# Taking a chunk's sums, its own product and its norm at other places in the order of work of a graph convolution

**Profiler page.** One profiled execution on the slowest core, in us unless ns is written; L12 is line 12 of the kernel. 1 busy time (PEld: TensorE's weight loads), 2 busy tenths in 40 slices (PEclk: granted clock), 3 DMA queues, 4 the chain that ended last, 5 costly groups with the idle time before them and its releaser, 6 DMA issues.

```text
span 2534.3 us, 25622 instructions
## 1 busy us (share of the span) xinstructions
PE 2015.3 (80%) x6702; PEld 1120.9 (44%) x6702; DVE 1453.7 (57%) x3379; ACT 1488.3 (59%) x2720; POOL 1488.3 (59%) x1574
## 2 busy tenths in 40 slices
PE   3357888798887888787874888878888888878888
PEld 3234444444444444444432444444444444444444
DVE  9746666666666666566652554544454544545444
ACT  8556666566666666566643555555554555545554
POOL 0266666656566666556616666666656666665662
PEclk9978999899898999899996998988998988889989
DMA  9976777767676777667726676667767666766663
GB/s 229 292 238 193 206 213 208 207 180 207 188 206 190 209 205 207 182 192 209 204 75 206 213 218 203 200 211 223 216 201 219 217 205 208 213 211 197 213 212 112
DMA packets 195465, 515.61 MB, mean 203 GB/s; under 512 B 44311, under 2 KB 45998, under 8 KB 195324
## 3 DMA queue, kind: packets, MB, share of 16 engines
q0 software_dynamic: 125120, 411.69, 55.2%
q1 hardware_dynamic: 67376, 101.91, 13.3%
q10 hardware_dynamic: 2828, 0.44, 0.1%
HBM read 473.08 MB, written 40.84 MB: 203 GB/s over the span
## 4 chain that ended last, share of the span: by engine, by line
PE 67%; issue 16%; ACT 7%; DVE 4%; another core or an unknown queue 3%; DMA 1%; POOL 1%; SPq 1%; ACTq 0%; DVEq 0%
PE ps L1093 30%; PE ps L1230 16%; PE ps L1223 8%; PE ps L1221 8%; PE ps L1088 4%; DVE low L918 2%; ACT high L597 2%; ACT ps L597 1%; ACT hots_full L549 1%; ACT arena L536 1%; ACT arena L555 1%; PE ps L1166 1%; PE ps L1164 1%; POOL arena L494 1%
## 5 line engine op out<-in xcount | busy, mean ns | idle before, releaser
L494 POOL DMA_INDIRECT arena<-table,idx_all x1564 | 1483.9, 949 | 946.0 <-issue 498.4
L918 DVE SCALAR_TENSOR_TENSOR low<-arena,ps 128x512 fp32r<-128x512 f32 x517 | 386.0, 747 | 388.3 <-issue 192.4
L922 DVE TENSOR_TENSOR low<-arena,ps 128x512 fp32r<-128x512 f32 x517 | 346.9, 684 | 450.4 <-issue 293.9
L1221 PE MATMUL ps<-high,hots 128*128 128x512 f32 x1034 | 580.9, 562 | 10.2 <-issue 9.3
L1230 PE MATMUL ps<-arena,hots_full 128*128 128x512 f32 x1060 | 556.1, 607 | 3.4 <-issue 3.3
L597 ACT ACTIVATE high<-arena 128x512 fp32r<-128x512 f32 x517 | 369.4, 715 | 104.2 <-PE ps L1230 31.5
L1223 PE MATMUL ps<-low,hots 128*128 128x512 f32 x1034 | 413.7, 400 | 6.7 <-issue 6.7
L1093 PE MATMUL ps<-arena 128*128 128x512 f32 x424 | 260.1, 770 | 176.6 <-issue 175.8
L598 ACT CAST high<-arena 128x512 fp32r<-128x512 f32 x517 | 319.0, 617 | 137.4 <-remote 58.7
L597 ACT ACTIVATE ps<-arena 128x512 fp32r<-128x512 f32 x517 | 353.7, 684 | 27.9 <-DMA arena<-table,idx_all 24.5
L892 DVE TENSOR_SCALAR hots<-iota_f,loc_all 128x128 fp32r<-128x128 f32 x1034 | 262.0, 298 | 130.0 <-issue 82.7
(11 more groups left out here) (133 smaller groups left out, 1362.4 us busy)
## 6 DMA issues: line engine op xcount, KB each, us to landing
arena<-table SPq DMA_DIRECT2D x106, 256.0 KB
arena<-table,idx_all POOLq DMA_INDIRECT x1564
table<-arena SPq DMA_DIRECT2D x53, 256.0 KB
arena<-in_x_dram SPq DMA_DIRECT2D x53, 256.0 KB
out_dram<-arena SPq DMA_DIRECT2D x53, 256.0 KB
table<-arena SPq DMA_DIRECT2D x10, 1120.0 KB
arena<-in_x_dram SPq DMA_DIRECT2D x9, 1120.0 KB
w_all<-in_L_gnn_W_dram SPq DMA_DIRECT2D x2, 1024.0 KB
```

The costliest lines, as they stand in the source:

```text
L494: nc.gpsimd.indirect_dma_start(out=rows[u][:, c, 0:RW if L == 0 else D], out_offset=None, in_=table[L][:, :], in_offset=bass.IndirectOffse ...
L918: nc.vector.scalar_tensor_tensor(out=low[a], in0=rows[u][:, c, 0:D], scalar=rows[u][:, c, D:D + 1], in1=high_ps[s % NB][:, :], op0=ALU.mul ...
L922: nc.vector.tensor_tensor(low[a], rows[u][:, c, 0:D], high_ps[s % NB][:, :], ALU.subtract).then_inc(s_low, 1)
L1221: nc.tensor.matmul(tx_ps[u][:, :], hot, high[a], start=c == 0, stop=False)
```

**Old kernel.**

| what | value |
|---|---|
| time, median of 3 | 2525.19 us (2521.36 to 2550.51) |
| profiled execution | 2536.26 us, span 2534.3 us |
| TensorE matmuls busy | 2015.3 us, 80% |
| VectorE busy | 1453.7 us, 57% |
| ScalarE busy | 1488.3 us, 59% |
| GpSimd busy (issuing gathers) | 1488.3 us, 59% |
| chain that ended last | TensorE 67%, issue 16%, ScalarE 7%, VectorE 4% |
| one high part, first layer | 684 ns into PSUM and 715 ns into SBUF |
| one low part, first layer | 747 ns |
| mean granted clock of TensorE | 0.912 |

**Task.**

```python
# x: 6250 x 512, E = 100000 edges src -> dst, sorted by dst; all weights 512 x 512
h = maximum(layernorm(x), 0)
norm = -dinv[src] * dinv[dst]                       # dinv = 1/sqrt(degree), 0 where none
def conv(x, W0, W1, b):
    tx = segment_sum(x[src] * norm[:, None], dst)   # the sums
    return x @ W0 + tx @ W1 + b                     # own product + product of the sums
h = conv(h, W1_0, W1_1, b1)
h = layer_norm(h) * gamma + beta
h = where(h >= 0, h, 0.01 * h)
out = x + conv(h, W2_0, W2_1, b2)
```

**Patch.** It alters the order of the steps on three engines and nothing that they compute. ScalarE takes the sums of chunk i - 1 behind the second high part of chunk i (before: the sixth), copies their transpose behind the fourth (before: the eighth), and takes the root for the norm of chunk i - 1 behind the ninth (before: that of chunk i - 2 behind the fourth). VectorE makes the statistics and norm of chunk i - 1 late in chunk i (before: those of chunk i - 2, earlier in it). TensorE transposes the sums behind slot 3, has the own product right behind that (before: behind slot 13), and the product of the sums behind slot 5 (before: slot 7).

```diff
 # ScalarE, a chunk
-                    highs(0, 4)
-                    if L == 0 and i >= 2:
-                        take_std(i - 2)
-                    highs(4, 5)
+                    highs(0, 1)
                     if L == 0 and i >= 2:
                         make_sloped(i - 2, u)
-                    highs(5, 6)
-                    copy_own(L, i, u)
+                    highs(1, 2)
                     if i >= 1:
                         take_tx(L, i - 1, 1 - u)
-                    highs(6, 8)
+                    copy_own(L, i, u)
+                    highs(2, 4)
                     if i >= 1:
                         copy_txT(L, i - 1)
-                    highs(8, NS)
+                    highs(4, 9)
+                    if L == 0 and i >= 1:
+                        take_std(i - 1)
+                    highs(9, NS)
 # VectorE, a chunk
-                    lows(0, 4)
-                    factor_hots(L, i, u, h, (4, 5))
-                    if i >= 2:
-                        if L == 0:
-                            epi = conv_stats(i - 2, u)
-                        else:
-                            finish2(i - 2, u, h - 1)
-                    lows(4, 5)
-                    if L == 0 and i >= 2:
-                        norm1(i - 2, u, epi)
-                    lows(5, 6)
-                    factor_hots(L, i, u, h, (8,))
+                    lows(0, 2)
                     if L == 0 and i >= 2:
                         finish1(i - 2, u)
+                    lows(2, 4)
+                    factor_hots(L, i, u, h, (4, 5))
+                    hots_of(L, i, 10, SLOTS)
                     if more and (L or i):
 
                         dve.wait_ge(s_slot, summed(L, i - 1, SLOTS))
                     next_hots(0, 3)
+                    lows(4, 6)
+                    factor_hots(L, i, u, h, (8,))
+                    next_hots(3, 7)
                     lows(6, 7)
-                    next_hots(3, 5)
+                    next_hots(7, 10)
                     lows(7, 8)
-                    factor_hots(L, i, u, h, (11, 13))
-                    next_hots(5, 10)
+                    factor_hots(L, i, u, h, (11,))
+                    if i >= 1:
+                        if L == 0:
+                            epi = conv_stats(i - 1, 1 - u)
+                        else:
+                            finish2(i - 1, 1 - u, (i - 1) // 2)
                     lows(8, 9)
+                    factor_hots(L, i, u, h, (13,))
                     if i <= NC - 3:
                         nc.vector.tensor_scalar(hotx_of(u), iota_f[:, :], col(loc_next, i), None,
                                                 ALU.is_equal).then_inc(s_hotx, 1)
+                    if L == 0 and i >= 1:
+                        norm1(i - 1, 1 - u, epi)
                     lows(9, 10)
-                    next_hots(10, SLOTS)
 # TensorE, a chunk
-                    slots(i, u, h, 0, 5)
+                    slots(i, u, h, 0, 4)
                     if i >= 1:
                         transpose_tx(L, i - 1)
-                    slots(i, u, h, 5, 8)
+                    dense_own(L, i, u)
+                    slots(i, u, h, 4, 6)
                     if i >= 1:
                         dense_tx(L, i - 1, 1 - u)
-                    slots(i, u, h, 8, 11)
+                    slots(i, u, h, 6, 11)
                     if i <= NC - 2:
                         transpose_own(L, i + 1, 1 - u, h + u)
-                    slots(i, u, h, 11, 14)
-                    if i < NC - 1:
-                        dense_own(L, i, u)
-                    slots(i, u, h, 14, SLOTS)
+                    slots(i, u, h, 11, SLOTS)
                     if i <= NC - 3:
                         next_first(L, i, u)
                     elif i == NC - 2:
                         close(u)
                     else:
                         carried(L, u)
-                        dense_own(L, i, u)
```

More of the change, by code:

```diff
@@ L653, in highs @@
                         make_high(L, i, u, h, splits_of(i)[a0:a1])
-                    highs(0, 4)
-                    if L == 0 and i >= 2:
-                        take_std(i - 2)
-                    highs(4, 5)
+                    highs(0, 1)
                     if L == 0 and i >= 2:
                         make_sloped(i - 2, u)
-                    highs(5, 6)
-                    copy_own(L, i, u)
+                    highs(1, 2)
                     if i >= 1:
                         take_tx(L, i - 1, 1 - u)
-                    highs(6, 8)
+                    copy_own(L, i, u)
+                    highs(2, 4)
                     if i >= 1:
                         copy_txT(L, i - 1)
-                    highs(8, NS)
+                    highs(4, 9)
+                    if L == 0 and i >= 1:
+                        take_std(i - 1)
+                    highs(9, NS)
                 chunks_of(act_step)
                 if L == 0:
-                    take_std(NC - 2)
                     make_sloped(NC - 2, 1)
@@ L1060, in dve_step @@
                                                 ALU.is_equal).then_inc(s_hotx, 1)
+                    if L == 0 and i >= 1:
+                        norm1(i - 1, 1 - u, epi)
                     lows(9, 10)
-                    next_hots(10, SLOTS)
                 if L:
                     dve.wait_ge(s_slot, summed(L, -1, SLOTS))
-                hots_of(L, 0, 0, SLOTS)
+                hots_of(L, 0, 0, 10)
                 chunks_of(dve_step)
[L1069 to L1074, removed]
+                if L == 0:
+                    finish1(NC - 2, 1)
+                    norm1(NC - 1, 0, conv_stats(NC - 1, 0))
+                    finish1(NC - 1, 0)
+                else:
+                    finish2(NC - 1, 0, (NC - 1) // 2)
             with dve.If(bad > 0):
```

**Forecast.** The prediction took TensorE, standing still behind ScalarE, as the engine that the chain follows. Net gains of 53 x 0.5 + 53 x 0.9, about 75 us, gave 2450 us, 8 in 10 between 2370 and 2565.

**Effect.** New time over old: 1.1234, so slower.

| | before | after |
|---|---|---|
| time, median of 10 runs each on one chip | 2530.11 us (2508.27 to 2550.51) | 2840.47 us (2819.55 to 2847.75) |
| ratio, 95% interval | | 1.1234 (1.1192 to 1.1275) |
| span of the profiled execution | 2534.3 us | 2838.0 us |
| TensorE matmuls busy | 2015.3 us, 80% | 2146.6 us, 76% |
| VectorE, ScalarE busy | 57%, 59% | 50%, 53% |

The changed kernel is 12% slower. Both layers lose: a chunk takes 25.6 us instead of 22.3 in the first and 24.6 instead of 22.2 in the second (distances between the products that close chunks, L1166, averaged over a layer behind its first ten chunks). That is 53 x (3.3 + 2.4) = 302 us of the 310 that the medians show.

What follows compares the result with a forecast made beforehand.

Steps and rivals of the forecast that it cites:

- the old waits would go: TensorE's waits for transpose (first layer) and product of the sums (second): mostly gone or covered, about or up to 2 us a chunk.
- slots 2 and 3 come some 2 us late: Start of every chunk: ScalarE has two high parts ready, not six; sums and own copy 1.3 us, each further part 1.2.
- waits for the copy of the transposed sums whose release could not be named: Second layer: TensorE waits 7.69 us for this copy; the moved own product covers 3.43 us of each wait, up to 2 a chunk.
- The sum of the forecast: Both layers, gains less losses: 53 x 0.5 + 53 x 0.9, about 75 us saved.
- shorter waits keep the clock: Second layer, TensorE: shorter waits keep the clock, part of a net gain counted as 1 us a chunk.
- the norm in the next chunk costs little: First layer, VectorE: statistics and norm stand before the last two low parts, leaving a gain of about 0.5 us a chunk.
- The way to the other side: Second-layer release stays uncovered, late slots add to it: 106 x 0.5 us more, 2580 us; slower by over 2% given 0.23.

**Why the prediction was wrong.**

The forecast was 2450 us and faster; the kernel took 2840.47 us, 12.3% more than before. The main cause: the change lets ScalarE reach the end of a chunk with only two high parts of the next one in hand, and in the same step moves the own product away from there, after which TensorE's mark (the semaphore) that the chunk is summed reaches ScalarE 3.9 us after the trace's end of the last product; this distance is called the delay. ScalarE can make no high part while it waits for that mark, so TensorE stops for 5.3 us a chunk. With the own product put back alone the delay fell to 0.58 and 0.14 us (medians of the two layers) and the loss from 12.3% to 2.7%. With the sums taken behind the fourth high part instead of the second, the delay stayed at 3.8 to 4.1 us but the loss was 3.8%. With both put back it was 1.0%.

- **That the old waits would go** was right. The waits for the transpose and for the product of the sums, 37.7 and 61.8 us in the 400 us windows of before, are not among TensorE's waits in the changed kernel. A stop of 5.3 us a chunk stands in their place.
- **That slots 2 and 3 come some 2 us late** is the step that failed. It counted taking the sums, the own copy and one high part from the moment when TensorE closes the chunk. These steps were sized well. In the changed kernel, at the chunk that TensorE closes at 1007.98, from the taking of the sums at 1011.83 to TensorE's next matmul at 1014.28 are 2.45 us, of which slots 0 and 1, whose high parts are ready, cover one. But they start 3.85 us later than was assumed (1007.98 to 1011.83): the delay was put at nothing, without a reason. The wait is 5.33 us, not 2. With the own product put back, a chunk with a short delay has a wait of 1.68 us there, and that kernel was still 2.7% slower than before.
- **What the delay hangs on.** In the second layer of before the sums were taken 0.14 us after the closing product, and the forecast left that as it was. But the change also moves the own product, on which this mostly hangs: without it ahead of the chunk's end the median delay was 2.9 us or more in every kernel that was run; with it, it was 0.1 to 0.7 us in most layers, but not in all (with both put back, 3.3 us in the first layer). Late marks were in the trace of before as well, as the waits for the copy of the transposed sums whose release could not be named (65.2 us of ScalarE's idle time in 400 us was put down to "remote"). There the transposes end at 1913.26 by the trace, their mark was raised at 1919.00, and the copy starts right behind it:

```profile
1912.66 0.60 PE L1088 MATMUL ps<-ident,arena 128*128 128x128 f32 x4
...
1919.02 0.58 ACT L630 COPY arena<-ps 128x512 f32<-128x512 f32 x1 [5.84 <-remote]
```

The change did cover those waits, as forecast, and met the delay at another mark, ahead of which ScalarE has more to do.
- **The sum of the forecast** does not follow from its own terms. It names about 2 us a chunk won and some 2 us a chunk lost, which leaves nothing but what the clock gives back, and yet counts 0.5 us a chunk won in the first layer and 0.9 in the second (where the text ahead of the sum has 1). By these terms a time near that of before was to be expected, not 75 us less.
- **That shorter waits keep the clock** failed with the size of the wait. The granted clock is 1.00 (2.4 GHz) up to 1011, two microseconds into the stop, and 0.50 (1.2 GHz) from 1012 to 1018. Slot 3 starts at 1015.50, at ScalarE's pace; from there to the end of the product of the sums at 1026.48 are 11.0 us. The same work with the durations that the chain of the kernel before has at the full clock (slot 3, the transposes, the own product, slots 4 and 5), and with the 3.60 us that the product of the sums takes here, already at the full clock, is 2 x 0.23 + 0.44 + 3.43 + 2 x 0.86 + 3.60 = 9.7 us. So the lower clock adds some 1.3 us to the 5.3 us of waiting in this chunk. By the Trainium skill, "TensorE: Matmul & The Clock Gate", Part 1, the clock has just these two levels and an idle TensorE loses the upper one; the trace agrees.
- **That the norm in the next chunk costs little** is not contradicted: with own product and sums put back and the norm left there, the loss is 1.0%. What the norm has of that was not measured by itself.
- **The way to the other side** that was named (waits that can't be named, added to the late slots) had the right sign and under a fifth of the size: 2580 us was given, 55 us more than before, and 2840 came, 310 us more. It rested on the old waits staying, and they went.

The Trainium skill, "Perfetto Trace Analysis", section "Tensor Engine Instruction (MATMUL, LD_WEIGHTS)", says that the end of a matmul in a trace is an estimate, and that the mark goes out only when PSUM has acknowledged the data. The traces agree that the two differ: 0.14 us in one order of work, 3.85 us in another. Why they differ by so much is not settled; the marks are held back and then let go together, and SyncE is slow at the same time (last section). Leaving the low products out left the delay at 3.91 us in the second layer, and cutting the gathers to a quarter of their bytes left it at 4.09 us.

**What to carry to other kernels.**

When a step is moved ahead of another engine's mark, look how long after the trace's end of the producer the consumers really start, in this kernel and at this place in the order; it is not a constant of the pair. An engine that both waits for that mark and feeds the producer should do its feeding first, as the producer runs only as long as the parts in hand last: here two slots lasted 1 us, against 3.9 us of delay. Of two moves made together, each may be nearly harmless alone: 2.7% and 3.8% with one or the other put back, 12.3% with both made.

**What the runs showed of the hardware.**

- TensorE's marks can come late by microseconds. An own product, which is eight float32 matmuls, ahead of the chunk's end makes that rarer, and does not rule it out. In the first layer of the changed kernel the sums are taken a median of 10.4 us after the product of the sums ended, another such block; the middle 80% of the chunks lie within 10.3 and 10.5 us. Chunks of 14 slots have a slot less of work in that stretch than those of 15, and a longer delay after the last product (4.5 and 3.9 us). With the sums taken behind the fourth high part, where TensorE does not stop at the same place, it is a median of 10.3 us again.
- In the changed kernel the marks right behind such a block are prompt: VectorE starts the statistics (L982) at 1026.52, when the product of the sums ends at 1022.88 + 3.60 = 1026.48. In the kernel before they often are not: a product of the sums that ends at 1925.63 by the trace has its mark at 1929.72.
- Late marks are held back and let go together. In the kernel before nine marks of TensorE were raised from 1929.63 to 1930.04, 0.04 to 0.09 us apart: that of the product of the sums above, that of transposes that end at 1927.85, and seven of slots. In the changed kernel the marks of three products that end at 1007.98, 1008.45 and 1008.95 were raised at 1011.70, 1011.75 and 1011.79. Behind the first of them TensorE has two products for each slot, which it starts at least 0.23 us apart (1007.82, 1008.05, 1008.28, 1008.56). Work of that length does not end within 0.09 us, however late it runs, so the marks themselves were held.
- SyncE, which issues the loads and stores, is slow in the same stretches. Its loads L375 and L377 follow one another after 2.85 us in the changed kernel (1005.87 and 1008.72), and after 0.53 us with the own product put back, where the delay was short:

```profile
999.17 0.35 SPq L375 DMA_DIRECT2D arena<-table  x1
999.70 0.37 SPq L377 DMA_DIRECT2D scal<-node_scales  x1
...
1006.36 0.35 SPq L387 DMA_DIRECT2D table<-arena  x1
```

The medians over the first layer are 2.83 and 0.73 us, and 0.67 in the kernel before. In the changed kernel the marks of a chunk's end that came over 1.5 us late were let go within 0.06 us of the start of an instruction of SyncE in 80 of 93 chunks, while SyncE's starts with such a margin cover only a twentieth of the time; in the chunk above SyncE's store L387 starts at 1011.60 and the marks come from 1011.62 on. With both moves put back it was so in 7 of 40 alone. Whether SyncE's work holds the marks, or something that no run touched slows both, is open.
- The granted clock falls at 1011.27, 2.3 us after TensorE's last product ends by the trace (1008.95), and before the marks arrive at 1011.62.
